# Re-ordering the weight split between GpSimd, VectorE and ScalarE in a vision tower with a mixture of experts

**Profiler page.** One profiled execution on the slowest core, in us unless ns is written; L12 is line 12 of the kernel. 1 busy time (PEld: TensorE's weight loads), 2 busy tenths in 40 slices (PEclk: granted clock), 3 DMA queues, 4 the chain that ended last, 5 costly groups with the idle time before them and its releaser, 6 DMA issues. The chain is left out here.

```text
span 218.0 us, 4734 instructions
## 1 busy us (share of the span) xinstructions
PE 189.5 (87%) x1549; PEld 147.3 (68%) x1549; DVE 135.5 (62%) x418; ACT 127.1 (58%) x296; POOL 142.1 (65%) x190
## 2 busy tenths in 40 slices
PE   0599999999998879889699999597599999999950
PEld 0599999999996657564366767374477666777630
DVE  3889997469986855677833666355635555544420
ACT  0533558984499999899576666416244444444430
POOL 7699846499999924999895887876223522222222
PEclk9999999999999999999999999969999999999996
DMA  5999999679478840766767234532521132222111
GB/s 187 423 423 312 382 398 419 242 252 414 124 219 233 231 143 11 202 196 194 225 190 216 52 102 129 152 81 46 118 35 21 18 36 47 45 42 45 18 18 18
DMA packets 17152, 36.29 MB, mean 166 GB/s; under 512 B 2633, under 2 KB 7017, under 8 KB 16489
## 3 DMA queue, kind: packets, MB, share of 16 engines
q1 hardware_dynamic: 13753, 27.43, 40.0%
q0 software_dynamic: 2944, 2.76, 8.8%
q10 hardware_dynamic: 432, 5.80, 6.4%
HBM read 31.63 MB, written 4.36 MB: 165 GB/s over the span
## 5 line engine op out<-in xcount | busy, mean ns | idle before, releaser
L413 POOL TENSOR_TENSOR experts<-stage,experts 128x528 bf16<-128x528 f32 x52 | 60.8, 1199 | 18.4 <-ACT experts L667 18.3
L1249 PE MATMUL ps<-experts 128*117 128x193 f32 (+1 forms) x320 | 56.6, 337 | 7.7 <-DVE experts L933 7.7
L1249 PEld LDWEIGHTS ps<-experts 128*117 128x117 f32 (+1 forms) x320 | 54.4, 187 | 8.4 <-DMA experts<-x_t 8.1
L1179 DVE TENSOR_TENSOR shared<-shared,ps 128x256 f32<-128x256 f32 x48 | 20.2, 421 | 47.3 <-ACT shared L834 41.4
L834 ACT ACTIVATE shared<-ps 128x256 f32<-128x256 f32 x48 | 18.4, 384 | 37.1 <-PE ps L1473 35.4
L667 ACT CAST experts<-stage 128x528 f16<-128x528 f32 x64 | 38.8, 631 | 1.5 <-DMA stage<-w_exp 1.5
L649 ACT ACTIVATE experts<-experts 128x468 f32<-128x468 f32 x40 | 22.6, 589 | 17.7 <-POOL experts L506 6.5
L618 POOL DMA_INDIRECT out<-shared x8 | 12.4, 1544 | 28.0 <-ACT shared L859 22.5
L1496 PE MATMUL ps<-experts,shared 128*128 128x192 f16 (+1 forms) x96 | 23.9, 249 | 1.6 <-DVE shared L1184 1.6
L1497 PE MATMUL ps<-experts,shared 128*128 128x192 bf16 (+1 forms) x96 | 23.9, 249 | 0.0
L1498 PE MATMUL ps<-experts,shared 128*128 128x192 f16 (+1 forms) x96 | 23.9, 248 | 0.0
(11 more groups left out here) (230 smaller groups left out, 338.7 us busy)
## 6 DMA issues: line engine op xcount, KB each, us to landing
stage<-w_exp SPq DMA_DIRECT2D x64, 264.0 KB, 3.2
experts<-x_t ACTq DMA_DIRECT2D x3, 1888.0 KB, 9.6
experts<-w_proj SPq DMA_DIRECT2D x4, 768.0 KB, 7.5
experts<-x_t SPq DMA_DIRECT2D x4, 472.0 KB, 8.2
experts<-x_t SPq DMA_DIRECT2D x1, 1888.0 KB, 14.7
slot_x<-experts SPq DMA_DIRECT2D x1, 1032.0 KB, 6.1
shared<-slot_x SPq DMA_DIRECT2D x8, 129.0 KB, 2.5
out<-h SPq DMA_DIRECT2D x1, 351.0 KB
```

The source lines that it names most:

```text
L413: ops.tensor_tensor(lo_w[:, to + EW:to + EW + PW], stage[:, n % STAGES, :], hi_w[:, to:to + PW], ALU.subtract).then_inc(split_pool if on_p ...
L1179: v.tensor_tensor(hid[:, n % 2, :], act[:, n % 2, :], pcol(n % 3, BLK, BLK), ALU.mult).then_inc(hid_ready, 1)
L1249: last = mm(dst, xbuf[:, t % 2, k, 0:m], gw[:, k, :], start=k == 0, stop=k == KT - 1)
```

**Timings so far.**

| | before |
|---|---|
| median of 3 runs | 222.15 us (221.55 to 223.92) |
| the profiled execution, time / span | 219.83 us / 218.0 us |
| PE (TensorE matmul) busy | 189.5 us, 87% of the span |
| POOL (GpSimd) busy | 142.1 us, 65% |
| DVE (VectorE) busy | 135.5 us, 62% |
| ACT (ScalarE) busy | 127.1 us, 58% |
| mean granted TensorE clock | 0.983 |

**Task.**

```python
def ffn(x, router_w, Wg, Wu, Wd):            # E = 8 experts, K = 2, D = 192, H = 768
    xf = x.reshape(N, D)
    top_logits, top_idx = top_k(xf @ router_w.T, K)
    top_w = softmax(top_logits)
    out = zeros_like(xf)
    for e in range(E):
        w_e = sum(top_w * (top_idx == e), axis=-1)
        h = silu(xf @ Wg[e].T) * (xf @ Wu[e].T)
        out = out + h @ Wd[e].T * w_e[:, None]
    return out
h = tok(x)
h = h + attn(layernorm(h))
h = h + ffn(layernorm(h), ...)
```

**Change tried.** GpSimd takes `low_parts(0)` after piece 42 (before: after 35) and `low_parts(1)` after piece 44 (before: after 38). It takes the rests up to piece 49 ahead of the index arithmetic, and the rests of 50 and 51 just ahead of the scatters. ScalarE casts 12 pieces rather than 8 between `rows(0)` and the loop, the six copies of `choice_copy` move into the loop's first six steps, and five exponentials become one, of a difference that VectorE takes. In the loop ScalarE casts piece 50 at step 2, 51 at step 3, and so on. VectorE takes piece 52 at step 3 and piece 63 at step 18 (before: 52 at step 8, 62 and 63 at step 20), and makes only two of the selection matrices ahead of the loop instead of four.

```diff
@@ -59,7 +59,7 @@
     STAGES = 7
     GROUPS = [(0, 3), (3, 5)]
     GN = 3
-    POOL_FIRST = 52
+    POOL_FIRST = 50
     VEC_TILES = (1, 2, 4)
     EPS = 1e-5
     BIG = 512.0
@@ -74,7 +74,7 @@
 
 
     VEC_PIECES = tuple(range(52, 64))
-    VEC_STEPS = (8, 9, 11, 12, 14, 15, 16, 17, 18, 19, 20)
+    VEC_STEPS = (3, 5, 6, 8, 9, 11, 12, 14, 15, 16, 17, 18)
 
     def on_pool(n):
         return n not in VEC_PIECES
@@ -201,6 +201,7 @@
         top = sb("top", [P, TILES, 8])
         logit = sb("logit", [P, TILES, E])
         topi = sb("topi", [P, TILES, 8], u32)
+        gap = sb("gap", [P, TILES])
         gexp = sb("gexp", [P, TILES])
         wsel = sb("wsel", [P, 3, TILES])
         hot = sb("hot", [P, 2, TILES, E])
@@ -343,6 +344,7 @@
         xnT_done = sem("xnT_done")
         xnT_ready = sem("xnT_ready")
         logits_done = sem("logits_done")
+        gap_ready = sem("gap_ready")
         gexp_ready = sem("gexp_ready")
         hot_ready = sem("hot_ready")
         share_ready = sem("share_ready")
@@ -533,11 +535,11 @@
             for t in range(TILES):
                 for k in range(2):
                     g.iota(xs[:, t, k, ROW - 2:ROW - 1].bitcast(i32), pattern=[[0, 1]], base=t * TOK, channel_multiplier=1)
-            rests(9, 36)
+            rests(9, 43)
             low_parts(0)
-            rests(36, 39)
+            rests(43, 45)
             low_parts(1)
-            rests(39, 43)
+            rests(45, POOL_FIRST)
 
 
             pool.wait_ge(place_ready, 1)
@@ -553,8 +555,6 @@
             link(g.tensor_tensor(wboth[0:TOK, 0], wboth[0:TOK, 2], meta[0:TOK, :, :, 1], ALU.subtract))
             g.tensor_scalar(meta[0:TOK, :, :, 2], wboth[0:TOK, 0], 4096.0, None, ALU.mult).then_inc(meta_ready, 1)
 
-
-            rests(43, POOL_FIRST)
 
             def over(w):
                 return spread(w.rearrange("p (o e) -> p o e", o=1), 1, TILES)
@@ -622,12 +622,11 @@
             pool.wait_ge(blank_out, 32)
             pool.wait_ge(xs_ready, len(GROUPS))
             pool.wait_ge(out_base, 32)
-            scatter_rows(0, 6)
+            rests(POOL_FIRST, 52)
+            scatter_rows(0, 5)
             add_out(0)
-            scatter_rows(6, 9)
-            add_out(1)
-            scatter_rows(9, 10)
-            for c in range(2, CHUNKS):
+            scatter_rows(5, 10)
+            for c in range(1, CHUNKS):
                 add_out(c)
 
         @block.scalar
@@ -812,20 +811,14 @@
             high_parts(34, 38)
             rows(0)
             keep_h1(0)
-            high_parts(38, 40)
-            for i in range(3):
-                choice_copy(i)
+            high_parts(38, 42)
             rows(1)
             keep_h1(1)
-            for i in range(3, 6):
-                choice_copy(i)
-            high_parts(40, 44)
-            sc.wait_ge(hot_ready, len(GROUPS))
-            for t in range(TILES):
-                last = a.activation(gexp[0:TOK, t:t + 1], top[0:TOK, t, 0:1], ACT.Exp, bias=top[0:TOK, t, 1:2], scale=-1.0)
-            last.then_inc(gexp_ready, 1)
+            high_parts(42, 48)
+            sc.wait_ge(gap_ready, 1)
+            a.activation(gexp[0:TOK, :], gap[0:TOK, :], ACT.Exp).then_inc(gexp_ready, 1)
             load_table(ACT.Silu)
-            high_parts(44, 46)
+            high_parts(48, 50)
 
             def silu(n):
                 sc.wait_ge(gu_done, n + 1)
@@ -859,7 +852,7 @@
                 a.activation(yc[:, c % YB, :], pcol(Y_BANKS[c % 2], 0, D), ACT.Copy, scale=w).then_inc(y_ready, 1)
 
             rows_high(0)
-            high = 46
+            high = 50
             for n in range(NSTEP):
                 c, r = divmod(n, STEPS)
                 silu(n)
@@ -869,7 +862,9 @@
                     rows_high(c + 1)
                 if r == 2 and c:
                     finish(c - 1)
-                if high < NP * E:
+                if n < 3 * len(GROUPS):
+                    choice_copy(n)
+                if n >= 2 and high < NP * E:
                     high_parts(high, high + 1)
                     high += 1
             hidden_high(NSTEP - 1)
@@ -1124,6 +1119,11 @@
                 v.tensor_tensor(either[0:TOK, t0:t1, :], first, hot[0:TOK, 1, t0:t1], ALU.add).then_inc(either_ready, 1)
                 v.tensor_copy(hot[0:TOK, 0, t0:t1], first).then_inc(hot_ready, 1)
 
+            def gap_of_top():
+
+                dve.wait_ge(hot_ready, len(GROUPS))
+                v.tensor_tensor(gap[0:TOK, :], top[0:TOK, :, 1], top[0:TOK, :, 0], ALU.subtract).then_inc(gap_ready, 1)
+
             front(0)
             for j in range(1, 3):
                 square_add(4, j)
@@ -1142,6 +1142,7 @@
             normed(1)
             choose(0)
             choose(1)
+            gap_of_top()
 
             def pick(c, val_c):
 
@@ -1167,9 +1168,8 @@
             shares()
             v.tensor_copy(place[:, :, :].rearrange("p t e -> p (t e)"), pcol(6, 0, te + E)).then_inc(place_ready, 1)
             v.tensor_copy(slot_val[0:TOK], chosen)
-            for c in range(1, PB):
-                pick(c, chosen[:, :, c:c + 1])
-            dve.wait_ge(picks_ready, PB)
+            pick(1, chosen[:, :, 1:2])
+            dve.wait_ge(picks_ready, 2)
 
             def gate(n):
 
@@ -1207,14 +1207,12 @@
                     hidden_low(n - 1)
                 if r == 1 and E <= c + 1 < CHUNKS:
                     rows_low(c + 1)
-                if r == 1 and PB <= c + 2 < E:
+                if r == 1 and c + 2 < E:
                     pick(c + 2, slot_val[0:TOK, :, c + 2:c + 3])
                 if r == 2 and 1 <= c <= E:
                     slot_facts(c - 1)
                 if n in VEC_STEPS:
                     rests(52 + VEC_STEPS.index(n), 53 + VEC_STEPS.index(n))
-                if n == VEC_STEPS[-1]:
-                    rests(63, 64)
             hidden_low(NSTEP - 1)
 
         @block.tensor
@@ -1484,8 +1482,6 @@
                 c, r = divmod(n, STEPS)
                 y = pcol(Y_BANKS[c % 2], 0, D)
                 pe.wait_ge(hidT_ready, n + 1)
-                if n == STEPS:
-                    pe.wait_ge(picks_ready, PB)
                 if r == 0 and c >= 2:
 
                     pe.wait_ge(y_ready, c - 1)
```

**Effect.** Slower: a run takes 1.4% more time than it did.

| | before | changed |
|---|---|---|
| median of 10 runs | 224.11 us (220.88 to 227.67) | 225.81 us (224.35 to 232.00, and one of 678.54) |
| ratio to the kernel before | 1 | 1.0139, 95% interval 1.0075 to 1.0203 |
| the profiled execution, time / span | 219.83 / 218.0 us | 225.76 / 223.9 us |
| mean granted TensorE clock | 0.983 | 0.965 |
| PE, DVE, ACT, POOL busy | 189.5, 135.5, 127.1, 142.1 us | 192.6, 134.7, 126.9, 141.8 us |

The change makes the kernel 1.4% slower, some 3 us by the ratio. The two profiled executions lie 5.9 us apart, and the one of before is faster than any of the ten timed ones; the traces are read for where the time moves, the ratio for how much.

A forecast was written before the change was run, and what follows sets the result against it. TensorE was taken to bound the kernel from 105 us on. The terms summed to +3.5 us, less 0.8 for gaps that may partly hide in it, giving 224.8 us, with a range of 220.5 to 228.5.

The forecast's parts named there:

- slower by over 1%: Outcome for the whole kernel against the one before, given 0.62; within 1% had 0.23, faster by over 1% had 0.15.
- Start of the loop, +3.9: Ahead of the loop: late low parts move the first gate product from 105.04 to near 108.9 us, +3.9 us.
- Lower clock, +0.8: At the loop's start: TensorE, idle some 4 us before it, may start at a lower clock, +0.8 us.
- Fewer selection matrices ahead of the first product, -0.7: Ahead of VectorE's first product: it has fewer selection matrices to make, -0.7 us.
- VectorE takes piece 52 at step 3, ScalarE casts it at step 4, +1.2: Loop steps 3 and 4: the cast stands behind a row copy, so VectorE's next product comes late, +1.2 us.
- ScalarE's cast of piece 57 held by its buffer, +0.5: In the loop: ScalarE meets piece 57 before GpSimd has freed its buffer, +0.5 us.
- No wait for the last pieces, -2.2: Before chunk 7: pieces 62 and 63 are done at step 18, so TensorE's wait for them goes, -2.2 us.
- Pauses beside the scatters, -0.8: Gaps beside the scatters, such as 2.25 us before 141.72, may partly hide in the summed loss: 0.8 us taken off.
- the way to the other side: From 139 to 149 us: about 6 us of scatter-caused gaps shrink as scatters start earlier; kernel about 219.5 us.
- that ScalarE saves time ahead of the loop: Ahead of the loop: ScalarE's saving is hidden behind the wait for the low parts; no size of its own given.

**Why the prediction was right, and the step that failed.**

The prediction was 224.8 us, 1.2% above the 222.15 us then known for the kernel before, with 0.62 on "slower by over 1%". Measured were 225.81 us and a ratio of 1.0139 (1.0075 to 1.0203). The main cause is the one it named: GpSimd now takes the rests of pieces 36 to 42 ahead of the first group of low parts, and 43 and 44 ahead of the second, and TensorE may pick the first tokens only behind both. (A rest is the bfloat16 remainder of a piece of the expert weights; the low parts are the same for the normed tokens.) In the trace TensorE waits 5.22 us for them and picks at 107.90 instead of 101.67. With the low parts made late in the kernel before, and nothing else changed, the loop started at 110.05 us instead of 105.04 and the kernel took 1.0103 (1.0031 to 1.0175) times as long.

That the number came so close is in part luck. The forecast sum was +3.5 us, less 0.8 for pauses. In the pair of traces the terms add up to +6.0 us, with one of them twice its forecast size and one absent, while the timed runs lie some 3 us apart; the trace of the kernel before is of an execution faster than any of the ten timed ones.

Point by point, with predicted and measured terms (the measured ones from one pair of traces):

- **Start of the loop, +3.9.** It was worked out as the low parts' end at 107.2 and the first product at 108.9. The low parts ended at 107.76 and the product came at 110.38. Of the 5.34 us, 0.71 were there before GpSimd's run of rests began and 0.74 are the picking matmuls at low clock (1.76 against 1.02 us), which leaves 3.9.
- **Lower clock, +0.8.** This term was mis-sized. Behind the idle 5.22 us TensorE's granted clock was 0.58 of full speed on average from 105 to 111 us (1.00 in the kernel before). That cost 0.74 us in the picking and 1.01 in step 0 (2.09 against 1.08 us to step 1): +1.75, twice the estimate.
- **Fewer selection matrices ahead of the first product, -0.7.** Steps 1 to 2 took 2.33 us against 2.91: -0.58.
- **VectorE takes piece 52 at step 3, ScalarE casts it at step 4, +1.2.** VectorE sat idle 3.11 us for that cast, and TensorE lost 1.15 us from step 5 to 6. With VectorE's old steps put back this loss was gone.
- **ScalarE's cast of piece 57 held by its buffer, +0.5.** This step is wrong: it would fall into step 9, and step 9 to 10 took 1.79 us, as before. Instead step 7 to 8 lost 1.64 us, because two of VectorE's rests took 1.65 and 1.02 us rather than 0.70 while GpSimd made the rests of 50 and 51 in the same stretch (2.79 us for two, 2.33 otherwise). With VectorE's pieces at their old steps, steps 7 to 8 took 3.03 us rather than 4.47.
- **No wait for the last pieces, -2.2.** Steps 20 to 21 took 1.79 us instead of 4.17: -2.38.
- **Pauses beside the scatters, -0.8 because part of the loss might hide in them; the way to the other side was that about 6 us of them shrink.** Neither came. The first scatter went from 132.18 to 129.50 us and the pauses from steps 16 to 19 to steps 11 to 13, with nearly the same length: from step 8 to step 20 the kernel before took 31.70 us and the changed one 31.50.

Another reading that failed stands outside the sum: that ScalarE saves time ahead of the loop, which the wait for the low parts hides. Its casts did not end sooner. It has twelve casts to make where it had eight, they go through seven buffers whose release waits for GpSimd, and they ended at 107.40 us, where those of before ended at 104.47. The change also makes one exponential of five, of a difference that VectorE takes. With the low parts early again and the five exponentials of before in place of that, TensorE had picked its rows at 103.35 us and then waited 6.94 us for ScalarE: the start came at 110.73, and the kernel took 1.0150 (1.0068 to 1.0231) times as long as the one before. The late low parts were one of several holds that end near the same time, and undoing them alone gave nothing: with the single exponential and VectorE's difference left in, the start came at 114.38 us and the ratio was 1.0285 (1.0214 to 1.0355).

What ties them together is GpSimd's run of rests ahead of the loop. Low parts placed behind it are late; low parts placed ahead of it leave a longer run behind them, and a small operation of VectorE did not end before that run did. In the kernel before, lengthening the run from four rests to seven, with nothing else changed, held a VectorE operation on 5 elements per partition (the tokens' expert shares) for 6.30 us (2.86 before) and cost 1.83% (1.0102 to 1.0264 as a ratio). With low parts early, exponentials and casts ahead of the loop as before and the run broken behind piece 42, the kernel took 221.81 us against 222.45, a ratio of 0.9978 (0.9934 to 1.0023), though what the change does inside the loop was still there, with the four displaced casts on top. With an unbroken run and otherwise the same edits it was 1.0139 (1.0094 to 1.0184). So the net loss of the change is made ahead of step 2; inside the loop the new delays and the 2.38 us gained at step 20 about cancel. That the late low parts are the hold in the changed kernel itself is read from its trace and from the kernel of before that got them alone; that run's interval does not exclude a share of another cause.

The Trainium skill, "SBUF — State Buffer", section "Who interferes with whom", says that a VectorE instruction with two SBUF inputs contends with a GpSimd instruction that reads SBUF, that one in a two-port mode contends with GpSimd too, and that whoever issues first has the shared ports for its whole instruction while the other fully blocks. The traces agree in kind: VectorE's difference (two SBUF inputs) was held beside rests of GpSimd, and so was the operation on the shares (one SBUF input, SBUF output; no trace shows whether it ran in a two-port mode). They differ in length: a VectorE operation was held for 9.04 us, through nine rests of 1.15 us each, and not for one. That these ports are what holds it is an inference from this fit; no run here tests it apart.

**What to carry to other kernels.**

When work moves to the front of one engine's queue, list everything behind it that another engine waits for, and take the time of the whole run, not of one item. Before a hold is removed, work out where the next one ends: here the loop started at 110.38 us behind the low parts, at 110.73 behind the casts through the ring and at 114.38 behind a held small operation, and taking away one hold bought nothing. Keep long unbroken runs of GpSimd operations away from the stretch in which VectorE has short operations between SBUF tensors on the path; a break in the run, placed where VectorE's result is needed, took the kernel from 1.0139 to 0.9978 of the time of the kernel before.

**What the runs showed of the hardware.**

- Two small VectorE operations on 117 x 5 float32 elements in SBUF were seen beside GpSimd's rests: the difference ahead of the exponential, and the operation on the shares, which took 0.16 us in two kernels where GpSimd was idle. One or the other took 2.86, 5.45, 5.46, 6.30, 8.92 and 9.04 us in six kernels beside a run of GpSimd's rests, and ended within 0.04 us of the run's end each time. Four others took 0.66 to 1.05 us: they began in a run too, and ended at a boundary between two rests, with one rest of the run left (the changed kernel and the one with VectorE's old steps, two each). Two more show nothing either way, as they began near such an end: 0.87 us, to the end of a run (the broken run), and 0.48 us, to the end of a low part. What lets some in between two rests and not others is open; it wasn't tried.
- VectorE's operations with a PSUM operand kept their time beside such runs: the first selection matrix took 0.82 us beside a run and with GpSimd idle, the copy of the ranks 0.17 us.
- Without a pause, steps 8 to 20 would take 25.6 us (four chunks of 1.79, 1.79 and 2.83 us). They took 31.70 us in the kernel before, 31.50 in the changed one, 30.13 with the run broken, and 27.33 and 27.23 in two kernels with the low parts early, casts 46 to 49 in the loop and an unbroken run. TensorE waits with the reason "issue" in many of these pauses, and ScalarE with "remote". Their length thus varies by over 4 us between kernels with nearly the same loop; their cause is open, and it blurs what a single trace says of a kernel's end. The Trainium skill, "Runtime: NRT & Kernel Launch", section "Instruction fetch mechanics", has the sequencer fetch its instructions by a DMA queue of its own and calls that mostly hidden; no run here shows whether these pauses are such fetches.
- In the kernel with the broken run, steps 34 and 35 took 4.67 and 3.47 us instead of 2.01 and 1.80. This is another wait: TensorE sat idle 2.38 us for the rows of chunk 12, whose load was issued at 182.49 us, behind the landing of chunk 8's add to the output (an indirect DMA of GpSimd, started at 178.96, 177.06 in the kernel before). Step 35 then ran at a lower granted clock, with matmuls of 0.63 us instead of 0.38.
